# Gate and up in one product of 512 columns, in the routed experts of a Mamba and mixture-of-experts layer

**Profiler page.** How to read it: one execution, slowest core, us unless ns; L and a number is a source line. 1 busy time by engine, 2 the same in 40 slices (tenths; PEclk the granted TensorE clock), 3 DMA queues, 4 the chain that set the end, 5 groups by cost and what they waited for, 6 DMA issues and landing times.

```text
span 760.8 us, 13878 instructions
## 1 busy us (share of the span) xinstructions
PE 649.2 (85%) x4078; PEld 574.3 (75%) x4079; DVE 435.6 (57%) x818; ACT 327.8 (43%) x657; POOL 236.4 (31%) x263
## 2 busy tenths in 40 slices
PE   3869989989989686989999988899999999999930
PEld 3658768868877575778888877888888888988830
DVE  6766888897877488775656564333333333333325
ACT  3744764864763252334445452333333333333311
POOL 2033254253154213367501051223322232223114
PEclk9979999999999689899999999999999999999985
DMA  5200000000000074453767737416143244311036
GB/s 210 104 1 1 8 16 8 8 14 7 7 15 15 21 260 159 204 209 117 289 250 276 300 133 294 173 41 248 34 146 137 86 199 161 119 41 41 21 114 238
DMA packets 25693, 89.89 MB, mean 118 GB/s; under 512 B 4480, under 2 KB 14720, under 8 KB 23488
## 3 DMA queue, kind: packets, MB, share of 16 engines
q1 hardware_dynamic: 20896, 79.28, 27.2%
q0 software_dynamic: 4768, 10.25, 4.3%
HBM read 56.58 MB, written 32.94 MB: 118 GB/s over the span
## 4 chain that ended last, share of the span: by engine, by line
PE 73%; DVE 11%; issue 6%; ACT 5%; DMA 3%; SPq 0%; DVEq 0%; POOL 0%; ACTq 0%
PE bank L1322 19%; PE bank L1324 17%; PE bank L1323 17%; PE bank L1440 3%; PE bank L1650 3%; PE bank L1431 2%; PE bank L1415 2%; DMA chosen_y<-ry,slot_rows 2%; PE bank L1423 1%; DVE res L1315 1%; DVE hl L1069 1%; ACT xc L582 1%; DVE gate L1067 1%; PE bank L1449 1%; PE bank L1382 1%
## 5 line engine op out<-in xcount | busy, mean ns | idle before, releaser
L1322 PE MATMUL bank<-ring,xsh 128*128 x312 | 103.7, 332 | 25.0 <-issue 25.0
L1324 PE MATMUL bank<-ring,xsl 128*128 x312 | 96.7, 310 | 0.0
L1323 PE MATMUL bank<-ring,xsh 128*128 x312 | 96.3, 309 | 0.0
L1283 DVE TENSOR_TENSOR rh<-rg,bank 128x384 f32<-128x384 f32 x78 | 38.0, 488 | 93.2 <-PE bank L1324 93.2
L512 POOL DMA_INDIRECT pair<-xn_d,slot_token x39 | 37.6, 963 | 170.5 <-PE bank L1622 129.2
L1322 PEld LDWEIGHTS bank<-ring,xsh 128*128 128x128 f32 x312 | 59.2, 190 | 34.0 <-issue 34.0
L1274 DVE TENSOR_TENSOR rhl<-bank,rhh 128x384 fp32r<-128x384 f32 x78 | 38.2, 491 | 80.8 <-ACT rhh L777 80.8
L1322 PE MATMUL bank<-x2h,ring 128*128 (+1 forms) x160 | 64.6, 404 | 7.6 <-DVE gate L1067 5.9
L1323 PE MATMUL bank<-x2l,ring 128*128 (+1 forms) x160 | 64.0, 400 | 0.0
L1324 PE MATMUL bank<-x2h,ring 128*128 (+1 forms) x160 | 63.3, 396 | 0.0
L717 ACT ACTIVATE hh<-gate 128x512 fp32r<-128x512 f32 x40 | 25.3, 632 | 88.1 <-DVE gate L1067 88.1
(11 more groups left out here) (248 smaller groups left out, 1752.3 us busy)
## 6 DMA issues: line engine op xcount, KB each, us to landing
split_d<-ring SPq DMA_DIRECT2D x24, 960.0 KB, 4.1
ring<-split_d SPq DMA_DIRECT2D x6, 3840.0 KB
staging<-experts_dram SPq DMA_DIRECT2D x10, 1920.0 KB, 8.3
picked<-chosen_y SPq DMA_DIRECT2D x16, 256.0 KB, 5.7
xn_d<-xn SPq DMA_DIRECT2D x16, 128.0 KB, 1.7
out_dram<-res SPq DMA_DIRECT2D x8, 256.0 KB, 4.1
res<-u_dram SPq DMA_DIRECT2D x1, 1536.0 KB, 9.7
w_in_s<-w_in_dram SPq DMA_DIRECT2D x1, 1288.0 KB, 6.6
```

The costliest lines, as they stand in the source:

```text
L1283: dve.tensor_tensor(rh[:, off:off + w], rg[:, off:off + w], bank[2 * half + 1][:, 0:w], ALU.mult).then_inc(rh_ready, 1)
L1322: pe.matmul(out, ah, bh, start=start, stop=False)
L1323: pe.matmul(out, ah, bl, start=False, stop=False)
L1324: return pe.matmul(out, al, bh, start=False, stop=stop)
```

**Starting point.**

| what | value |
|---|---|
| time, median of 3 runs | 762.65 us |
| profiled execution, its own time | 762.71 us |
| span in its trace | 760.8 us |
| PE busy | 649.2 us (85%) |
| PEld busy | 574.3 us (75%) |
| DVE busy | 435.6 us (57%) |
| ACT busy | 327.8 us (43%) |
| POOL busy | 236.4 us (31%) |
| share of PE in the chain that ended last | 73% |
| share of "issue" in that chain | 6% |
| from 500 to 700 us: PE busy in each 40 us | 36.45 to 36.95 us |
| from 500 to 700 us: granted TensorE clock | 1.00 |

**Computes.**

```python
def reference(u, ...):
    x = u                                      # (4, 512, 256), float32
    x = x + attn_ref(_layernorm(x), ...)       # Mamba-2 mixer, not touched by the change
    x = x + ffn_ref(_layernorm(x), ...)

def ffn_ref(x, w_router, wg, wu, wd, sg, su, sd):
    # E=8 experts, TOPK=2, H=256, I=640, NSH=2 shared experts, 2048 tokens
    scores = sigmoid(einsum('th,eh->te', xt, w_router))
    topk_w, topk_i = top_k(scores, TOPK);  topk_w = topk_w / sum(topk_w, -1)
    comb = zeros((T, E)).at[arange(T)[:, None], topk_i].add(topk_w)
    gate = silu(einsum('th,eih->tei', xt, wg))
    up = einsum('th,eih->tei', xt, wu)
    expert_out = einsum('tei,ehi->teh', gate * up, wd)
    out = einsum('te,teh->th', comb, expert_out)
    # plus the two shared experts, the same products over all tokens
```

**Modification.**

- Gate and up of a piece are one product now: the moving operand takes the same columns of gate and of up (2 x 256, 2 x 256, 2 x 128), into one bank. A tile has three pieces instead of two pieces with two products each: 18 matmuls of 512 or 256 columns instead of 24 of 384 or 256.
- The five turns of the gated product stand in one group behind down of the previous tile; ScalarE and VectorE copy and split them as 4 + 1 blocks.
- The wait for the expert's weights, with its register load, stands on VectorE ahead of the making of `xsl`, for which TensorE waits in any case.
- TensorE loads two places at the head of the loop of two tiles and one between the two tiles, and no other register; the place's bounds became `% PLACES`, and several waits that others imply are gone.

```diff
-HALVES = ((0, 3 * P), (3 * P, 2 * P))
+THIRDS = ((0, 2 * P), (2 * P, 2 * P), (4 * P, P))
+PARTS = len(THIRDS)
...
-            def silu(n, half):
-                off, w = HALVES[half]
-                act.wait_ge(rg_ps, 2 * n + half + 1)
+            def silu(n, third):
+                off, w = THIRDS[third]
+                act.wait_ge(rg_ps, PARTS * n + third + 1)
                 if not isinstance(n, int) or n:
-                    act.wait_ge(rh_ready, 2 * n + half - 1)
-                act.activation(rg[:, off:off + w], bank[2 * half][:, 0:w], ACT.Silu).then_inc(rg_ready, 1)
-
-            def turned(n, half):
-                off, w = HALVES[half]
-                act.wait_ge(rht_ps, 2 * n + half + 1)
+                    act.wait_ge(rh_ready, PARTS * (n - 1) + third + 1)
+                act.activation(rg[:, off:off + w], bank[third][:, 0:w], ACT.Silu).then_inc(rg_ready, 1)
+
+            def turned(n):
+                act.wait_ge(rht_ps, n + 1)
                 act.wait_ge(ry_ps, n)
-                act.activation(rhh[:, off // P:(off + w) // P, :], bank[4 + half][:, 0:w].rearrange("p (i t) -> p i t", t=P), ACT.Copy).then_inc(rhh_ready, 1)
+                act.activation(rhh[:, 0:4, :], bank[4][:].rearrange("p (i t) -> p i t", t=P), ACT.Copy).then_inc(rhh_ready, 1)
+                act.activation(rhh[:, 4, :], bank[5][:, 0:P], ACT.Copy).then_inc(rhh_ready, 1)
 
...
             silu(0, 1)
+            silu(0, 2)
             turned_in(1)
-            turned(0, 0)
+            turned(0)
 
             def routed_tile(n, more):
                 silu(n, 0)
-                turned(n - 1, 1)
                 silu(n, 1)
+                silu(n, 2)
                 if more:
                     turned_in(n + 1)
                 result(n - 1)
-                turned(n, 0)
+                turned(n)
 
             with act.Fori(1, SLOTS - 1) as n:
                 routed_tile(n, True)
             routed_tile(SLOTS - 1, False)
-            turned(SLOTS - 1, 1)
             result(SLOTS - 1)
 
...
-            def turned(n, half):
-                off, w = HALVES[half]
-                part = slice(off // P, (off + w) // P)
-                dve.wait_ge(rhh_ready, 2 * n + half + 1)
-                dve.tensor_tensor(rhl[:, part, :], bank[4 + half][:, 0:w].rearrange("p (i t) -> p i t", t=P), rhh[:, part, :].bitcast(F32),
+            def turned(n):
+                dve.wait_ge(rhh_ready, 2 * n + 1)
+                dve.tensor_tensor(rhl[:, 0:4, :], bank[4][:].rearrange("p (i t) -> p i t", t=P), rhh[:, 0:4, :].bitcast(F32),
                                   ALU.subtract).then_inc(rhl_ready, 1)
-
-            def gated_tile(n, half):
-                off, w = HALVES[half]
-                dve.wait_ge(rg_ready, 2 * n + half + 1)
-                dve.wait_ge(ru_ps, 2 * n + half + 1)
+                dve.wait_ge(rhh_ready, 2 * n + 2)
+                dve.tensor_tensor(rhl[:, 4, :], bank[5][:, 0:P], rhh[:, 4, :].bitcast(F32), ALU.subtract).then_inc(rhl_ready, 1)
+
+            def gated_tile(n, third):
+                off, w = THIRDS[third]
+                dve.wait_ge(rg_ready, PARTS * n + third + 1)
                 if not isinstance(n, int) or n:
-                    dve.wait_ge(rht_ps, 2 * n + half - 1)
-                dve.tensor_tensor(rh[:, off:off + w], rg[:, off:off + w], bank[2 * half + 1][:, 0:w], ALU.mult).then_inc(rh_ready, 1)
-
+                    dve.wait_ge(rht_ps, n)
+                dve.tensor_tensor(rh[:, off:off + w], rg[:, off:off + w], bank[third][:, w:2 * w], ALU.mult).then_inc(rh_ready, 1)
+
+            def expert_loaded(n):
+
+                dve.wait_ge(ring_loaded, dve.value_load(need_i[0:1, bass.ds(n, 1)], min_val=16, max_val=16 * (NE - 1)))
+
+            expert_loaded(0)
             turned_in(0)
             add_shared(1, CH - 1)
-            gated_tile(0, 0)
-            gated_tile(0, 1)
+            for third in range(PARTS):
+                gated_tile(0, third)
+            expert_loaded(1)
             turned_in(1)
 
             def routed_tile(n, more):
 
-                turned(n, 0)
+                turned(n)
                 gated_tile(n + 1, 0)
-                turned(n, 1)
                 gated_tile(n + 1, 1)
+                gated_tile(n + 1, 2)
                 if more:
+                    expert_loaded(n + 2)
                     turned_in(n + 2)
 
             with dve.Fori(0, SLOTS - 2) as n:
                 routed_tile(n, True)
             routed_tile(SLOTS - 2, False)
-            turned(SLOTS - 1, 0)
-            turned(SLOTS - 1, 1)
+            turned(SLOTS - 1)
 
...
-                else:
-                    pe.wait_ge(xsl_ready, n)
                 for k in range(KT):
                     last = pe.transpose((bank[3] if first else bank[7])[:, k * P:(k + 1) * P], xs[:, side, k * P:(k + 1) * P], ident[:])
                 last.then_inc(xst_ps, 1)
 
             def place_at(n):
-                return pe.value_load(place_i[0:1, bass.ds(n, 1)], min_val=0, max_val=PLACES - 1)
-
-            def weights(place, part_, at, w):
-                return ring[:, bass.ds(place, 1), part_, at:at + w].rearrange("p o n -> p (o n)")
-
-            def tile_gate_up(n, half, place):
-
-                off, w = HALVES[half]
-                pe.wait_ge(xsl_ready, n + 1)
-                for g, done, freed in ((0, rg_ps, rg_ready), (1, ru_ps, rh_ready)):
-                    if not isinstance(n, int) or n:
-                        pe.wait_ge(freed, 2 * n + half - 1)
-                    for k in range(KT):
-                        at = (k * 2 + g) * INTER + off
-                        last = three(bank[2 * half + g][:, 0:w], xsh[:, k, :], xsl[:, k, :], weights(place, 0, at, w), weights(place, 1, at, w), k == 0, k == KT - 1)
-                    last.then_inc(done, 1)
-
-            def tile_turn(n, half):
-
-                off, w = HALVES[half]
-                pe.wait_ge(rh_ready, 2 * n + half + 1)
-                if not isinstance(n, int) or n:
-                    pe.wait_ge(rhl_ready, 2 * n + half - 1)
-                for i in range(w // P):
-                    last = pe.transpose(bank[4 + half][:, i * P:(i + 1) * P], rh[:, off + i * P:off + (i + 1) * P], ident[:])
+                return pe.value_load(place_i[0:1, bass.ds(n, 1)]) % PLACES
+
+            def gate_up_weights(place, part_, k, off, w):
+                return ring[:, bass.ds(place, 1), part_, k * 2 * INTER:(k + 1) * 2 * INTER].rearrange("p o (g n) -> p (o g) n", g=2)[:, :, off:off + w]
+
+            def down_weights(place, part_, i):
+                return ring[:, bass.ds(place, 1), part_, GU + i * DM:GU + (i + 1) * DM].rearrange("p o n -> p (o n)")
+
+            def tile_gate_up(n, third, place):
+
+                off, w = THIRDS[third]
+                if third == 0:
+                    pe.wait_ge(xsl_ready, n + 1)
+                for k in range(KT):
+                    last = three(bank[third][:, 0:2 * w], xsh[:, k, :], xsl[:, k, :], gate_up_weights(place, 0, k, off, w),
+                                 gate_up_weights(place, 1, k, off, w), k == 0, k == KT - 1)
+                last.then_inc(rg_ps, 1)
+
+            def tile_turn(n):
+
+                pe.wait_ge(rh_ready, PARTS * n + PARTS)
+                for i in range(IT):
+                    last = pe.transpose(bank[4 + i // 4][:, i % 4 * P:(i % 4 + 1) * P], rh[:, i * P:(i + 1) * P], ident[:])
                 last.then_inc(rht_ps, 1)
 
             def tile_down(n, place):
 
-                pe.wait_ge(rhl_ready, 2 * n + 1)
+                pe.wait_ge(rhl_ready, 2 * n + 2)
                 pe.wait_ge(ry_ready, n)
                 for i in range(IT):
-                    at = GU + i * DM
-                    if i * P == HALVES[1][0]:
-                        pe.wait_ge(rhl_ready, 2 * n + 2)
-                    last = three(bank[6][:, 0:DM], rhh[:, i, :], rhl[:, i, :], weights(place, 0, at, DM), weights(place, 1, at, DM), i == 0, i == IT - 1)
+                    last = three(bank[6][:, 0:DM], rhh[:, i, :], rhl[:, i, :], down_weights(place, 0, i), down_weights(place, 1, i), i == 0, i == IT - 1)
                 last.then_inc(ry_ps, 1)
-
-            def place_loaded(n):
-
-                need, place = pe.value_load(need_i[0:1, bass.ds(n, 1)], min_val=16, max_val=16 * (NE - 1)), place_at(n)
-                pe.wait_ge(ring_loaded, need)
-                return place
 
             pe.wait_ge(experts_ready, 3)
             turn_in(0, 0)
@@ -1673,30 +1666,31 @@
             for j in range(STORED, NE):
                 low, count = low_count(j)
                 pe.wait_ge(low, count + 4)
-            here = place_loaded(0)
-            tile_gate_up(0, 0, here)
-            tile_gate_up(0, 1, here)
+            here = place_at(0)
+            for third in range(PARTS):
+                tile_gate_up(0, third, here)
             pe.wait_ge(added, NSH * TILES)
             turn_in(1, 1)
-            tile_turn(0, 0)
-
```

(31 more changed lines are left out.)

**Estimate beforehand.** The prediction took TensorE as the limit of the routed stage, with idle gaps at tile heads, and summed 762.7 - 15 - 6 - 0.5 + 1 = 742 us, 8 times in 10 between 730 and 753 us.

**After the run.** Faster: a run takes 3.4% less time than it did.

| | before | changed |
|---|---|---|
| time, median of 3 and of 4 runs | 762.65 us | 737.52 us |
| ratio to before | 1 | 0.9663, 95% interval 0.9626 to 0.9699 |
| span in the trace | 760.8 us | 736.3 us |
| PE busy | 649.2 us (85%) | 642.6 us (87%) |
| DVE busy | 435.6 us (57%) | 440.5 us (60%) |

One further run of the kernel before took 939.56 us, in the slow state of the chip, and is left out.

A forecast was written before the change was run, and what follows sets the result against it.

The forecast's parts named there:

- The cause it named: At each routed tile's head TensorE sits 0.52 us in issue and restarts slowly, about 0.8 us; 25.0 us idle in all.
- The wider products: Gate and up products in the routed stage: 3.5 us a tile before and after, so 0 to 1 us gained in all.
- The second tile's head loses its whole 0.8 us: Second tile of each loop: just one load at its head, behind five turns, so the gap vanishes: 19 x 0.8 = 15 us.
- The first tile's head keeps most of its gap, only 0.3 us off: First tile of each loop keeps two loads and the branch, loses the wait against a register: 19 x 0.3 = 6 us.
- The prediction's own other case: Gaps at both tile heads of the loop vanish: 31 us go, giving 731 us; no chance of its own given.
- No loss to new waits but 1 us at the ends: VectorE's new load fits in 1.7 us of slack; the first and last tiles' longer way loses together about 1 us.
- a wait for `xsl`: Strongest opposite case: TensorE waits about 1 us for xsl in every tile, 770 us with later copies; slower had chance 0.05.
- The forecast of 21 us less about 1 us: Routed tile heads: 15 us gained at second tiles and 6 us at first tiles, less about 1 us at the ends.

**Why the prediction was right, and where its terms missed.**

The prediction was 742 us (730 to 753); the kernel took 737.5 us. The cause it named is the measured one, but two terms of its sum were wrong in opposite directions, a gain by about 11 us and a loss by about 5 us, so part of the closeness is luck.

**The main cause.** Before, TensorE loaded two values from SBUF into registers at the head of each tile (`need`, the count of ring loads that the tile waits for, and the place of its weights) and one more ahead of down. It sat in issue for 25.0 us in all, once a tile, and after each gap the first product took 0.44 us instead of 0.17 us. In the changed kernel that idle time is 1.1 us, and a tile takes 6.0 us instead of 6.9 us. What mattered was one load a tile: with nothing but the load of `need` and its wait moved from TensorE to VectorE, the kernel before took 738.9 us (ratio 0.9707). With the wait moved but the load left on TensorE, unused, it took 762.5 us (ratio 0.9997). So the load is the cost, not the wait against a register. All of the change's register part together, without its wider products and grouped turns, took 737.4 us, the same as the whole change.

**Why a load that TensorE's matmuls could cover costs time.** The views of the profile leave out the register, semaphore and branch instructions of TensorE's own queue, but the traces hold their records. In the kernel before, this queue is never at rest: over 13 turns of the loop, from 530 to 709 us, each of these instructions starts at most 0.39 us after the one before it, and the longest steps are the register loads themselves. So the queue's own work sets the 13.7 us of a turn of two tiles, against about 12.0 us of matmuls (twice 3.46 + 0.22 + 1.76 + 0.55 us). In it the load of `need` takes 0.75 us: 0.10 us for its address, 0.36 us for the load, and 0.29 us for the check of its bounds. Without the two loads of `need` a turn took 12.2 us. In the changed kernel the queue has time to spare: in an undisturbed tile it stands still at the turns for about 1.0 us.

**The wider products: 0 to 1 us.** Right for this change. From the chain, 12 products at 0.17 us and 12 at 0.12 us became 12 at 0.23 us and 6 at 0.12 us, 3.5 us a tile either way, and the register part alone is as fast as the whole change. With all loads kept, though, columns alone do not set the time: the wide products and grouped turns then took 752.2 us (ratio 0.9854). The queue has a register step of 0.124 us for two of each three products, and a turn has 44 of them instead of 52.

**The second tile's head loses its whole 0.8 us.** Right in size, 15 us over 19 such heads. The reason given, that one load behind five turns is hidden where two are not, is only half of it. The five turns do hide loads: with the wide products and grouped turns but all loads kept, this head showed no gap even with two. But moving a load away from a head is not enough: in the kernel before, with one of the head's two loads moved into the middle of the tile before, the time stayed at 761.8 us. The idle time only shifted: 0.03 us at that head, 0.09 us ahead of down, 0.72 us instead of 0.60 us at the other head, since the queue had as much to do as before.

**The first tile's head keeps most of its gap, only 0.3 us off.** Wrong. This is the term that was mis-sized: the head lost its whole gap of 0.60 to 0.68 us and the slow first product, about 0.9 us and not 0.3 us, so 17 us and not 6 us over 19 such heads. Two loads still stand there, behind the branch, and the chain shows five turns and then the first product at once. I priced the wait against a register, which costs nothing that can be measured, and put at nothing what the queue saves in all: three of six loads in a turn, and the checks of bounds. By its records, the queue of the changed kernel rests at the turns, then needs 1.4 us to come to the first product of this head, and the product starts 1.6 us after that rest. With all loads and checks kept beside the wide products and grouped turns, it needs 2.0 us at the first head, where a gap of about 0.35 us stays, and 1.6 us at the second, where none does. The prediction's own other case, in which both heads vanish (731 us), is what happened to the heads.

In the Trainium skill, the page "DMA: Bandwidth & Descriptors", section "Latency and other measured facts", gives a `tensor_load` a floor of about 600 ns. The traces here do not agree: the record of one of these loads lasts 0.30 us, and the queue's next instruction starts 0.36 us after it. The measurement decides.

**No loss to new waits but 1 us at the ends.** Wrong: this term left out a loss. The forecast looked for a wait for `xsl`, the low part of the gathered tokens (there were 0.2 us), and overlooked `rhl`, the low part of the turned product, which VectorE makes from ScalarE's copy. Tiles that come every 6.0 us instead of every 6.9 us leave less slack between the copies of a turned tile and down. Beside a ring load of 3840 KB a scatter of a tile's result landed after 8.3 us instead of the usual 2.4 us; ScalarE, with one result buffer, waited for it, and TensorE idled for `rhl` for 5.9 us in 6 times, against 1.4 us before. Five tiles took 7.0 to 8.0 us instead of 6.0 us, 7.1 us in all, where before one tile took 1.3 us extra. With two result buffers in turn these waits vanished but for the last tile's, and the kernel took 729.7 us. The ends themselves took 0.6 us more (39.4 us instead of 38.8 us behind the last head).

On the lateness of the scatter, the same page of the Trainium skill, section "Issuing engines are not separate DMA queues", says that transfers of all issuing engines run on the same 16 DMA engines and interleave. The trace fits it: all five scatters that GpSimd issued at most 0.3 us after a ring load by SyncE were late. That sharing the engines is what delays them is not shown by a run of its own.

**The sum, as it should have been.** Between the first and the last tile, 38 distances x 0.84 us = 32 us, less 7.1 - 1.3 = 5.8 us for late scatters: 26 us. Measured: 25.6 us. The forecast of 21 us less about 1 us came near because an understated gain and an overlooked loss partly cancelled.

**What to carry to other kernels.**

When an engine that sets the pace shows small "issue" gaps at a regular place, count all the register loads of the loop, not those at the gap: shifting one within the same queue gave nothing, giving one per tile to an engine with slack gave 2.9%. Such a load and its wait can move to whichever engine makes something that the busy engine waits for anyway. And when a loop gets faster, look for a single buffer that is freed by a transfer: its slack shrinks by what the loop gains, and one second buffer was worth another 8 us here.

**What the runs showed of the hardware that was not expected.**

- A register load from SBUF with its address step and bounds check costs TensorE's queue about 0.75 us even when nothing uses the value (13.7 us against 12.2 us for a turn of two tiles); 0.29 us of it is the check.
- A product whose weights lie at an address from a register costs that queue time of its own: 0.124 us for two of each three products here, in which the array spends 0.35 us on three products of 256 columns.
- A break of only 0.03 us makes a head 0.29 us longer: from the start of the last turn to that of the third product it is 0.75 us with the break (one load moved into the tile before) and 0.46 us without any (register part alone).
- A stall on one engine costs more than its idle time. In the changed kernel the five waits for `rhl` inside the loop were 0.64 to 1.12 us long (4.2 us together), yet the tiles they fell in took 7.1 us longer: beside the slow first product of down (0.38 us), three of them were followed by an issue gap of 0.27 or 0.28 us at the next head, where otherwise there is none.
